# Constant matmuls in TensorE's gaps around the last chunk's routing of a two-layer block

**Trace summary.** How to read it: one execution, slowest core, us unless ns; L and a number is a source line. 1 busy time by engine, 2 the same in 40 slices (tenths; PEclk the granted TensorE clock), 3 DMA queues, 4 the chain that set the end, 5 groups by cost and what they waited for, 6 DMA issues and landing times.

```text
span 775.3 us, 17172 instructions
## 1 busy us (share of the span) xinstructions
PE 641.5 (83%) x6872; PEld 300.9 (39%) x6872; DVE 561.4 (72%) x1346; ACT 453.4 (58%) x875; POOL 154.7 (20%) x204
## 2 busy tenths in 40 slices
PE   4578988999998999899999999679768998624990
PEld 2443322333333333333332332426624555513880
DVE  6889899898888888888978652557877688630333
ACT  2512565777777776677778888333267878203430
POOL 7711010101011120010110111300112004452451
PEclk9957999999999999999999999969888999555996
DMA  4556800000600003200000000500000001003006
GB/s 130 148 146 122 203 1 1 3 1 1 121 4 1 2 1 78 47 2 1 1 2 1 2 2 1 232 14 1 0 2 3 3 3 32 19 17 74 25 28 176
DMA packets 32532, 31.99 MB, mean 41 GB/s; under 512 B 5124, under 2 KB 28812, under 8 KB 32196
## 3 DMA queue, kind: packets, MB, share of 16 engines
q1 hardware_dynamic: 29836, 27.77, 14.2%
q0 software_dynamic: 1792, 2.54, 1.1%
q10 hardware_dynamic: 824, 0.59, 0.3%
HBM read 20.64 MB, written 11.12 MB: 41 GB/s over the span
## 4 chain that ended last, share of the span: by engine, by line
PE 55%; DVE 26%; ACT 8%; issue 4%; DMA 2%; SPq 2%; POOL 2%; POOLq 0%; DVEq 0%; ACTq 0%
PE ps L1361 52%; DVE tmax L1051 11%; DVE KS L1187 3%; ACT pT L806 3%; SPq L469 2%; ACT QS L783 2%; DVE stats L946 2%; DVE nrm L960 1%; POOL slot_in_dram L702 1%; PE ps L1457 1%; ACT KS L885 1%; ACT KS L884 1%; DVE mv L951 1%; DMA KS<-picked_dram 1%; PE ps L1450 1%
## 5 line engine op out<-in xcount | busy, mean ns | idle before, releaser
L1051 DVE TENSOR_REDUCE tmax<-ps 128x1 f32<-128x512 f32 (+3 forms) x640 | 348.3, 602 | 56.2 <-PE ps L1361 52.4
L806 ACT ACTIVATE pT<-ps 128x512 f32<-128x512 f32 (+3 forms) x640 | 289.3, 546 | 120.4 <-PE ps L1361 119.2
L1361 PE MATMUL ps<-KS,QS 64*128 64x512 bf16 (+3 forms) x640 | 158.9, 366 | 31.9 <-DVE tmax L1051 18.0
L1361 PE MATMUL ps<-QS,KS 64*128 64x512 bf16 (+3 forms) x1280 | 164.9, 349 | 1.2 <-ACT pT L806 0.5
L1361 PE MATMUL ps<-pT,Vg 128*32 128x512 f32 (+3 forms) x1280 | 150.5, 543 | 2.2 <-ACT shared L791 1.8
L680 POOL TENSOR_SCALAR_AFFINE_SELECT pT<-pT 128x512 f32<-128x512 f32 x64 | 40.6, 634 | 385.1 <-ACT pT L806 384.9
L1361 PEld LDWEIGHTS ps<-KS,QS 64*128 64x128 bf16 x640 | 48.1, 94 | 171.6 <-DVE tmax L1051 132.1
L1361 PEld LDWEIGHTS ps<-QS,KS 64*128 64x128 bf16 x1280 | 63.6, 95 | 49.2 <-ACT pT L806 19.1
L1361 PE MATMUL ps<-causal,ident 64*128 64x64 bf16 (+1 forms) x512 | 49.7, 213 | 0.0
L610 POOL TENSOR_TENSOR rstd<-ve,neghalf 128x4 f32<-128x4 f32 x20 | 20.4, 1022 | 134.3 <-DVE ve L955 134.3
L1187 DVE SCALAR_TENSOR_TENSOR KS<-ps,KS 128x1024 f32<-128x1024 f32 x32 | 38.9, 1216 | 8.2 <-ACT KS L885 8.2
(11 more groups left out here) (205 smaller groups left out, 668.3 us busy)
## 6 DMA issues: line engine op xcount, KB each, us to landing
QS<-in_L_ffn_w_dram SPq DMA_DIRECT2D x2, 2048.0 KB, 10.4
qk_parts_dram<-shared SPq DMA_DIRECT2D x24, 128.0 KB, 2.6
KS<-qk_parts_dram SPq DMA_DIRECT2D x12, 192.0 KB
picked_dram<-zeros SPq DMA_DIRECT2D x1, 2048.0 KB, 17.9
KS<-picked_dram SPq DMA_DIRECT2D x8, 256.0 KB, 4.3
slot_in_dram<-zeros SPq DMA_DIRECT2D x1, 1320.0 KB, 12.5
QS<-qk_parts_dram SPq DMA_DIRECT2D x20, 64.0 KB
QS<-qk_parts_dram SPq DMA_DIRECT2D x6, 192.0 KB
```

What stands on the lines that cost most here:

```text
L806: act.activation(pT[:, u % 3, j, off:CW], ps[:, n % HG, off:CW], ACT.Exp, scale=SCALE)\
L1051: dve.tensor_reduce(tmax[:, it % 2, HG * qi + 2 * pr + o, kc:kc + 1], ps[:, ring_bank(('piece', 2 * a + o)), 0:piece_width(a)], AX.X, ALU. ...
L1361: return pe.matmul(o, lhsT, rhs, start=start, stop=stop, skip_group_check=True)
```

**Starting point.**

| what | value |
|---|---|
| time, median of 3 runs | 779.85 us (778.83 to 779.89) |
| the profiled execution's own time | 777.0 us |
| its span | 775.3 us |
| mean granted TensorE clock | 0.914 of full speed |
| TensorE busy (matmul) | 641.5 us, 83% |
| VectorE busy | 561.4 us, 72% |
| ScalarE busy | 453.4 us, 58% |
| GpSimd busy | 154.7 us, 20% |

**Reference program.**

```python
# second layer, x: 2048 x 128 after the first layer
qkv = layernorm_mod(x) @ w_qkv.T                      # 8 heads of 16
qp = elu(q @ proj) + 1;  kp = elu(k @ proj) + 1       # 128 features, per head
out = (qp @ (kp.T @ v)) / (qp @ kp.sum + 1e-8)        # in each block of 32 tokens
x = x + ga * (out @ w_out.T + b_out)
h = layernorm_mod(x)
gates = softmax(h @ router_w + router_b)              # 8 experts
# top 2; position of a token in an expert = cumulative count; at most 320 rows each
buf[e, pos] = h[token]
y = sum over the token's experts: gate * (gelu(buf[e] @ w1[e] + b1[e]) @ w2[e] + b2[e])
x = x + gb * y
```

**Change tried.** A helper `keep_busy(n, bank)` multiplies constant tiles (ones, 128x128, by ones broadcast to 512 columns, bf16) n times into a PSUM bank that nothing reads before it is overwritten. `fill` calls it at set places of the loop from the last chunk on. On GpSimd a memset of one element follows the indirect transfers of the last chunk's second, third and fourth tile and raises a new semaphore, `sending`; after the first two of the three GpSimd waits for its own memset. TensorE's last three groups of fillers wait for the three steps.

```diff
+        sending = sem("sending")
...
                         pool.indirect_dma_start(
                             slot_in[:, :], bass.IndirectOffsetOnAxis(ap=slot_w[:, k, i:i + 1], axis=0),
                             nrm[:, i, :], None, bounds_check=SLOTS - 1, oob_is_err=False).then_inc(scattered, 16)
+                        if (i, k) in ((TILES - 3, 1), (TILES - 2, 1), (TILES - 1, 1)):
+                            pool.memset(cden[0:1, 0:1], 0.0).then_inc(sending, 1)
+                            if i < TILES - 1:
+                                pool.wait_ge(sending, i - TILES + 4)
...
+            def keep_busy(n, bank):
+
+                for _ in range(n):
+                    mm(ps[:, bank, :], onesb[:, :], onesb[:, :].unsqueeze(1).to_broadcast([P, 4, P]))
...
+            def fill(t, h):
+
+                if t == CH - 1 and h in (2, 3):
+                    keep_busy((2, 4)[h - 2], 7)
+                if t == CH - 1 and h == 4:
+                    pe.wait_ge(y1_read, CH - 1)
+                    keep_busy(3, 0)
+                if t == CH - 1 and h >= 6:
+                    pe.wait_ge(on_ready, 2 * (CH - 1) + 1)
+                    keep_busy(2, 1)
+                if t == CH:
+                    keep_busy({0: 4, 1: 2, 2: 16, 4: 2, 7: 14}.get(h, 0), 5)
+                if t == CH + 1 and h == 5:
+                    for n in range(3):
+                        pe.wait_ge(sending, n + 1)
+                        keep_busy((10, 10, 14)[n], 5)
...
                     between(t, h)
+                    if t >= CH - 1:
+                        fill(t, h)
```

**Outcome.** About level: a run takes 0.25% more time than it did.

The changed kernel takes 781.12 us (median of 18 runs, 779.64 to 782.55) where the kernel before takes 779.61 us (median of 18 runs, 777.2 to 780.03): a ratio of 1.0025, 95% interval 1.0017 to 1.0034, so it is slower, by 1.9 us going by the ratio and 1.5 us by the medians. The profiled execution after has a span of 778.2 us against 775.3 us, and a mean granted clock of 0.93 against 0.914. The clock rose, and so did the time.

A forecast was written before the change was run, and what follows sets the result against it. Bounds in turn: VectorE nearly full until 665 us, one chain alternating between engines, then GpSimd's sixteen scatters from 683.4 us. Sum: 779.85 - 1.7 + 0.6, about 778.8 us, between 776.8 and 781.8 us.

The forecast's parts named there:

- The clock holds, and the third chunk's scatters start 1.5 to 1.8 us earlier.: Last chunk's chain: fillers fit the 4.83 us gap, X comes about 2.7 us earlier, scatters 1.5 to 1.8 us earlier.
- GpSimd as a second bound, because it had idled only 1.46 us before the rstd.: Ahead of the scatters: GpSimd, busy with the chunk before, doesn't follow the whole 2.7 us gain.
- Its small terms: GpSimd around the last rstd: 0.3 us gained ahead, 0.2 us behind, less 0.4 us for two fillers before the positions.
- Two steps on GpSimd at 0.3 us each.: Among the last chunk's scatters: two memsets with waits, estimated to cost 0.3 us each, 0.6 us in the sum.
- The clock gained for the first expert buys little, because the metadata comes at a fixed time.: First expert: TensorE done sooner would only wait, metadata reaching VectorE at 716.03 us; idleness there was 0.31 us.
- The strongest way to a slower time: After 662 us: clock not held, 16 fillers take 6.6 us in 4.83 us; about 782 us; slower by over 0.2%: chance 0.23.

The follow-up runs named there:

- the early fillers alone: Changed kernel without the three paced filler groups and the GpSimd memsets and waits, keeping fillers up to the last positions; ratio 1.0011 (0.9999 to 1.0023) against the kernel before.
- the second trace: The changed kernel run once more, unaltered, against the kernel before: 781.64 us against 778.91 us, ratio 1.0037 (1.0021 to 1.0052).

**Why the prediction was wrong.**

The change made the kernel slower, 1.0025 times (1.0017 to 1.0034), where a gain of about 1 us was forecast. The main cause is in two parts. The memsets and waits that GpSimd runs among its scatters lengthen the chain on which the loads of the slots and all behind them wait, by 1.1 us. And TensorE, kept at 2.4 GHz by the fillers, gets through the first expert's first tiles so early that it idles 2.40 us until VectorE has the slots' metadata (0.31 us before, by its weight loads, which count 2.59 us after); the clock falls just behind that stretch and the experts take 1.53 us longer. With the memsets and waits alone the kernel took 1.0011 times the time (0.9998 to 1.0024), and its scatters 20.29 us against 19.20 us; the time alone doesn't show this part, the traces do. With ten more fillers in the 2.4 us wait and all else as changed it took 1.0008 times (0.9999 to 1.0017), and the experts 40.79 us against 42.30 us. With these ten fillers and without the memsets and waits it took 0.9995 times (0.9979 to 1.0011), no difference that can be measured; some 0.34 us of that come from SyncE, which sent its sixteen loads in 9.00 us and not 9.34 us with the fillers released by other semaphores.

The forecast added up to 1.1 us less: 1.7 us gained ahead of the scatters, 0.6 us lost among them, nothing in the experts. The traces have 0.20 us gained, 1.10 us lost and 1.53 us lost, 2.43 us more in all. So two terms carry most of the miss: the gain that didn't come (1.5 us) and the experts' loss put at nothing (1.5 us). With either of them as forecast the change would have cost about 0.9 us; with both, it would have gained 0.6 us.

Step by step:

- **The clock holds, and the third chunk's scatters start 1.5 to 1.8 us earlier.** This is the first step that failed. The clock was held past 660 us, where it had fallen, but fell between 664 and 668 us, after the last features. The code has no fillers at the sixth head (h = 5): none ran for 5.2 us (660.28 to 665.50 us), TensorE idled for 1.41 us of them, and the clock fell while the next two ran. Whether fillers there would have held it isn't shown. Six fillers then ran at 1.2 GHz on the chain itself, two in 1.01 us ahead of the last head's values and four in 1.89 us ahead of the transposes, whose matmuls therefore began 0.6 us after their input was ready. What the projection (1.16 us, not 2.07 us) and the transposes gained at the clock regained near 672 us paid for just that: the last chunk's rstd (the reciprocal square roots of its norm) began at 677.38 us against 677.41 us. From the third chunk's norm to its first scatter the six traces with fillers show 0.10 to 0.32 us less than before; 1.5 to 1.8 us was forecast. With only the fillers up to the last positions the kernel took 1.0011 times the time (0.9999 to 1.0023), so no gain shows there either.
- **GpSimd as a second bound, because it had idled only 1.46 us before the rstd.** Not tested: the chain ahead of it hardly moved, so this bound never came to count. Its small terms can be read: the 0.3 us forecast ahead of the rstd came (the second chunk's scatters began 9.46 us after the third chunk's rstd, 9.74 us before), of the 0.2 us behind it 0.07 us.
- **Two steps on GpSimd at 0.3 us each.** The mechanism was right, the size was not. No row stood behind the 0.3 us; the trace has 0.55 us each, 1.10 us together. The memset itself is 0.09 us; the rest is the wait for it, after which the next scatter begins 0.78 us later and not 0.30 us after its predecessor. In the Trainium skill, "GPSIMD Engine Reference", section "Instruction dispatch", the completion of a GpSimd instruction holds back only what waits on its semaphore and not the next instruction. The trace agrees: the memset starts at 698.36 us, with no gap behind the scatter, and the scatter that has to wait starts 0.78 us behind the memset's end.
- **The clock gained for the first expert buys little, because the metadata comes at a fixed time.** This is the second step that failed. It buys nothing, as forecast, but the reasoning stopped one step early. A TensorE that is done sooner at a fixed appointment waits longer, and behind the longer wait the clock fell: the stretch 720 to 724 us has a granted clock of 0.57 where it was 1.00, and with the wait filled it stayed at 1.00. The prediction had the 0.31 us of idleness in its rows and used it only to say that nothing was to be gained.
- **The strongest way to a slower time: the fillers run at half clock and push the chain, about 782 us.** The size was near (781.12 us), but by luck: its own terms, 1.8 us in the gap, 1 us ahead of it and 0.6 us for the memsets, add up to 783.2 us and not 782 us, and the loss came another way. The first half happened, since the clock did fall after the last features. But it cost nothing on balance: the sixteen fillers began at 674.82 us, when the clock was back, took 3.62 us and ended 1.38 us before the next transposes. The loss came from the scatters and the experts.

On the clock, the Trainium skill says in "TensorE: Matmul & The Clock Gate", section "What's actually happening", that "the default state is throttled, and activity releases the throttle". The traces agree in both directions: thirty-four fillers from 698.51 us on bring the granted clock from 0.50 to 1.00 by 704 us while nothing else runs on TensorE, and behind the idle stretch that ended at 719.98 us the clock falls, to 0.57 on average from 720 to 724 us.

What stays open is how often the clock falls at the metadata wait. It fell in both traces of the changed kernel (idle 2.40 and 2.41 us) and in none of the others (1.78 us and less), but that is one profiled execution for each run. The mean granted clock over all executions points the same way without proving it: 0.929 and 0.927 in the 18 and 12 executions of the changed kernel, 0.931 in the 13 with the wait filled, where one fall as traced (0.57 over the 4 us from 720 to 724 us) takes 0.002 off the mean; single executions of one kernel differ by more. Also open is the 1.0011 of the early fillers alone: no stage that they touch is longer in the trace, only the transfers are.

**What to carry to other kernels.**

Before keeping TensorE warm, follow its work to the next appointment that another engine or a transfer sets: if it gets there sooner, it waits longer, and the clock it was given can be lost at the wait, where real work follows. Pace fillers by events that exist already, such as the landing of a transfer on a semaphore of its own, and not by instructions on the engine whose chain sets the end. And count a filler at half clock, 0.47 us here (four in 1.89 us) and not 0.23 us (sixteen in 3.62 us) for 512 columns, wherever the clock may not hold, above all if it stands ahead of an operation on the chain.

**What was not expected of the hardware.**

The clock fell although TensorE had been at full clock and busy for 8.61 of the 9.60 us ahead of its wait of 2.40 us (8.93 us in the second trace), and the experts took 1.53 and 1.65 us longer for it. In both traces it fell only after TensorE had resumed, 0.5 us after in the first. In the second the first matmuls behind the wait still ran at full clock (1.09 us), and the up projection 1.6 us later at half (4.02 us, not 2.42 us). A one-element memset on GpSimd with a wait of GpSimd for it made a row of scatters 0.55 us longer, six times its own 0.09 us. Sixteen loads that SyncE sent behind waits on four semaphores took 9.00 us to send, and 9.32 to 9.34 us behind a wait on one. And a mean granted clock that rises from 0.914 to 0.93 can go with a longer time.
